# Key gathers of a graph attention kernel: two in flight instead of four

**Profiler page.** One profiled execution on the slowest core, in us unless ns is written; L12 is line 12 of the kernel. 1 busy time (PEld: TensorE's weight loads), 2 busy tenths in 40 slices (PEclk: granted clock), 3 DMA queues, 4 the chain that ended last, 5 costly groups with the idle time before them and its releaser, 6 DMA issues.

```text
span 1628.2 us, 25364 instructions
## 1 busy us (share of the span) xinstructions
PE 1477.9 (91%) x6330; PEld 879.8 (54%) x6330; DVE 922.8 (57%) x2169; ACT 221.1 (14%) x530; POOL 1010.2 (62%) x1112
## 2 busy tenths in 40 slices
PE   4988999999988997999779999968999999799996
PEld 2455555555556554666445555526555666455553
DVE  8577732334454888988868887722534443222333
ACT  1554210000010111111000022340111011000000
POOL 1488367666527777885067777606777760677673
PEclk9988999999986998899879999985999999899998
DMA  8300288898822131111078888740123111788897
GB/s 305 126 20 21 97 312 304 293 313 296 265 70 71 50 107 41 39 33 50 30 246 297 286 279 267 227 148 2 51 60 108 41 50 49 266 298 304 281 307 265
DMA packets 86808, 271.76 MB, mean 167 GB/s; under 512 B 32156, under 2 KB 32531, under 8 KB 86743
## 3 DMA queue, kind: packets, MB, share of 16 engines
q0 software_dynamic: 51072, 199.44, 38.4%
q1 hardware_dynamic: 34807, 65.62, 11.2%
q10 hardware_dynamic: 864, 5.90, 1.0%
HBM read 239.28 MB, written 31.62 MB: 166 GB/s over the span
## 4 chain that ended last, share of the span: by engine, by line
PE 68%; DVE 9%; issue 8%; POOL 7%; DMA 5%; DVEq 2%; ACT 1%; POOLq 0%; SPq 0%; PEldq 0%; ACTq 0%
PE ps L1253 15%; PE ps L1293 13%; PE ps L1226 12%; PE ps L1295 6%; PE ps L1296 5%; PE ps L1124 5%; POOL ring L488 5%; DVE zw L962 4%; PE ps L1167 2%; PE ps L1187 2%; PE ps L1170 2%; DMA ring<-rows,idxr 2%; PE ps L1074 2%; PE ps L1045 2%; PE ps L1087 1%
## 5 line engine op out<-in xcount | busy, mean ns | idle before, releaser
L1253 PE MATMUL ps<-wreg,hT 128*128 128x384 f32 x1440 | 484.3, 499 | 7.3 <-PEq L1246 6.6
L459 POOL DMA_INDIRECT ring<-rows,idxr x304 | 302.9, 996 | 211.5 <-PEq L1281 99.1
L488 POOL DMA_INDIRECT ring<-keys,idxr x312 | 332.1, 1065 | 153.3 <-issue 89.2
L1253 PEld LDWEIGHTS ps<-wreg,hT 128*128 128x128 f32 x1440 | 279.4, 195 | 200.8 <-issue 21.4
L1293 PE MATMUL ps<-ring,zw 128*128 x664 | 223.5, 495 | 14.0 <-DVE zw L1022 13.7
L1226 PE MATMUL ps<-ring,zw 128*128 x664 | 220.3, 493 | 8.6 <-DVE zw L851 8.6
L459 POOL DMA_INDIRECT ring<-rows,idx x152 | 145.3, 956 | 98.4 <-PE ps L1226 68.1
L957 DVE TENSOR_TENSOR hn<-hn,al 128x1024 f32 (+1 forms) x166 | 137.7, 830 | 119.8 <-POOL al L506 77.7
L1293 PEld LDWEIGHTS ps<-ring,zw 128*128 128x128 f32 x664 | 124.7, 191 | 107.2 <-issue 38.1
L1020 DVE TENSOR_TENSOR ring<-ring,al x166 | 159.4, 960 | 40.3 <-SPq L377 26.4
L1226 PEld LDWEIGHTS ps<-ring,zw 128*128 128x128 f32 x664 | 126.3, 192 | 97.1 <-issue 30.3
(11 more groups left out here) (185 smaller groups left out, 1224.4 us busy)
## 6 DMA issues: line engine op xcount, KB each, us to landing
wreg<-in_L_gnn_W SPq DMA_DIRECT2D x11, 2304.0 KB, 9.8
rows<-stage SPq DMA_DIRECT2D x30, 386.0 KB, 2.5
rows<-stage SPq DMA_DIRECT2D x30, 384.5 KB, 2.8
stT<-targets_row ACTq DMA_DIRECT2D x6, 960.0 KB
ring<-keys,idxr POOLq DMA_INDIRECT x312, 2.6
ring<-rows,idxr POOLq DMA_INDIRECT x304, 4.5
rows<-stT SPq DMA_DIRECT2D x10, 384.0 KB, 2.9
xs<-in_x SPq DMA_DIRECT2D x3, 1152.0 KB, 13.2
```

The lines of the kernel that those rows point to most:

```text
L459: nc.gpsimd.indirect_dma_start(ring[:, t % (2 * RING), 0:WIDTH[l]], None, rows[l], bass.IndirectOffsetOnAxis(idx[:, t:t + 1], 0)).then_inc ...
L488: nc.gpsimd.indirect_dma_start(kb[:, n % KSEMS, t % KB, 0:4], None, keys[l], bass.IndirectOffsetOnAxis(idxr[:, t:t + 1], 0)).then_inc(k_in ...
L1253: last = mm(ps[:, 2 * (nt % 2) + h, 0:HALF], hT[:, k, nt * P:(nt + 1) * P], wreg[:, r % 2, k, h * HALF:(h + 1) * HALF], start=(k == 0), st ...
```

**Starting point.**

| | us |
|---|---|
| median of three executions | 1624.23 |
| the profiled execution, its own time | 1630.08 |
| its span in the trace | 1628.2 |
| key gathers on GpSimd (312), busy | 332.1 |
| projections on TensorE (1440 matmuls), busy | 484.3 |
| layer 1: first key gather, last scores begin, last full maximum on VectorE, first row gather | 483.28, 761.25, 808.45, 817.72 |
| layer 2: first key gather, last scores begin, last turned maximum on TensorE, first row gather | 1103.76, 1342.65, 1381.34, 1386.63 |

**Computes.**

```python
xr = jnp.einsum('nd,rdf->rnf', x, W)            # 3 projections of every node
qi = xr[etype, dst] @ q
kj = xr[etype, src] @ k                          # the key of an edge
alpha = jax.nn.leaky_relu(qi + kj, 0.2)
m = jax.ops.segment_max(alpha, dst, num_segments=n_nodes)
e = jnp.exp(alpha - m[dst])
z = jax.ops.segment_sum(e, dst, num_segments=n_nodes)
msg = (e / z[dst])[:, :, None] * xr[etype, src]
out = jax.ops.segment_sum(msg, dst, num_segments=n_nodes) + b
```

**Modification.**

`KFLIGHT`, the number of semaphores that the key gathers of each attention layer go through in turn, is two in place of four. Nothing else is edited; every use of it follows.

```diff
 KB = 4 * PAIRS_STEP
 KBATCHES = 2 * NPAIR // KB
 KSEMS = 3
-KFLIGHT = 4
+KFLIGHT = 2
 assert KB % KFLIGHT == 0
```

**Effect.** Slower: a run takes 2.0% more time than it did.

With two key gathers in flight the kernel takes 1659.72 us (median of nine executions, 1654.28 to 1666.88) beside 1628.46 us (ten executions, 1624.14 to 1633.72): 1.0197 times as long, with a 95% interval of 1.0176 to 1.0217. That is some 32 us more. The profiled execution took 1665.7 us and has a span of 1663.9 us.

What follows compares the result with a forecast made beforehand. The key stage ends when VectorE and TensorE are through, so GpSimd's slower gather batches count only beyond what these can wait: +49 us in each attention layer, 1624 + 98 = 1722 us, between 1692 and 1745.

Steps and rivals of the forecast that it cites:

- the nearly even split between the layers: Both attention layers' key stages: each was predicted to end 49 us later.
- what a landing costs: GpSimd's key gathers: 3.88 us from start to going on, 3.71 in layer 2; two in flight take 3.8 and 3.7 us.
- The predicted batches: Twelve key gathers with scoring: about 24.5 us instead of 19.7 in layer 1, 22 instead of 16.6 in layer 2.
- the first two batches: GpSimd's start of each layer's key gathers: they start at once, are paced too, and add about 13 us.
- eleven periods of 4.8 us: Layer 1's batches up to the scoring at 733.39: eleven longer periods add about 51 us, scoring near 798.
- layer 2's batch of today: Layer 2's batch of twelve gathers with scoring before the change, put at 16.6 us.
- The other side: Landings visible 2.6 to 2.8 us after start: two take about 2.9 us, time stays about 1627 us; within 0.2% given 3%.
- Its rule for layer 1: VectorE, 17 of 83 pairs left at about 3.5 us each, ends near 857 instead of 808.45: +49 us.
- 78 us of later scores: Layer 2's last scores near 1421 instead of 1343, with TensorE's projections ending at 1381; row gathers start 49 us later.
- Its way of reckoning from the last scores to the end: Layer 2: after last scores near 1421, last pairs, one projection and maxima transposes; row gathers near 1436 instead of 1386.6.
- No byte moved more or less: Whole kernel: the change moves no byte more or less and leaves the later row gathers untouched.

**Why the prediction was wrong.**

The prediction said 1722 us, 98 us more, between 1692 and 1745; measured are 1659.72 us, 32 more. The direction, the place and the nearly even split between the layers were right, the size was three times too large.

**The main cause of the measured loss.** A key gather now waits for the landing of the one before the last. GpSimd stands idle 69.9 us ahead of its key gathers (27.8 and 42.1 us in the two layers, above the 0.30 us that stand ahead of each gather anyway), where it was 6.4. Nearly all of that is late landings: 64 gaps of 0.6 us and more hold 63.2 us of it, most of them behind landings of 2.6 to 4 us. The usual landing costs next to nothing, since with one gather in flight the unrolled gathers start 2.5 to 2.7 us apart and two issues fill 2.5 us. The scores come 20.2 and 36.6 us later in the two layers; 14.2 and 18.3 us of that reach the end of the stages, 32.5 in all. With the change in the first layer alone the kernel took 1.0095 times as long, in the second alone 1.0087.

**The step that failed: what a landing costs.** The prediction took 3.88 and 3.71 us from a gather's start to the next instruction, from two places in the trace, both the last gather of the loop that handles the data-dependent last batch. It then charged that to every pair of gathers of both layers. With one gather in flight the trace shows both kinds: 3.5 us between starts in that loop in layer 2, whose waits compare with values computed in registers, and mostly 2.5 to 2.7 us in the unrolled batches, which hold 156 of a layer's 168 gathers. Landings in the loop are also somewhat later by the profile, 2.8 us against 2.3 in the median of layer 2; what makes up the rest of the difference was not isolated. The predicted batches of 24.5 and 22 us were 21.1 and 20.1 us, against 19.7 and 16.9 before; the first two batches, predicted 13 us longer each time, were 5.3 us longer in layer 1 and 1.6 in layer 2 (scoring at 521.77 after a first gather at 483.49, before 516.21 after 483.28; 1152.04 after 1120.30, before 1133.94 after 1103.76). Two smaller slips do not matter beside this: eleven periods of 4.8 us are 53 us and were put at 51, and layer 2's batch of today was put at 16.6 us.

**The other side that was named.** The prediction gave 3% to an unchanged time, and named the case: a landing is visible 2.6 to 2.8 us after a start. That reading of the usual landing was the right one, but its conclusion missed the spread: the median landing of layer 2 after the change is 2.3 us, the latest on record 6.8 us. With four in flight a landing had about 5 us before anything waited for it, with two about 2.5 (an estimate, from issues 1.25 us apart). With three in flight, some 3.75 us, the kernel took 1.0024 times as long: one more gather covers most of the spread.

**What delays the late ones.** With the stored rows narrowed to 8 values the loss of a batch in layer 2 fell from 3.18 to 1.45 us, in layer 1 from 1.35 to 0.71, and TensorE's stall from 13.2 to 3.7 us. So about half of it is the bursts of row stores that run beside the gathers. The longest landings belong to the weight loads of 2304 KB: of 22 recorded landings over 5 us in the traces of all kernels tried, 20 are of gathers started from 0.8 us before to 5.2 us after one, and with narrow rows such a landing still took 6.1 us. They are few, though: of the 63.2 us, about 15 stand behind gathers started while a weight load was on its way, some 10 us each. The Trainium skill, on its page DMA: Bandwidth & Descriptors, in the section Latency and other measured facts, says that access to device memory takes 0.2 us on average but 2 us at high load and that this is the main part of a DMA's fixed cost; the traces agree in direction and go further in size, with 2.3 us in the median and 6.8 us beside a row store and a weight load. What makes the rest of the other half late stays open; no run left the weight loads out.

**Slack.** How lateness reaches the end was the second thing that the prediction had wrong, and it erred to the other side. Its rule for layer 1 was that VectorE ends 17 pairs of 3.5 us behind the twelfth scoring. With the measured scoring at 753.81 that is 813, some 5 us later than before; VectorE began its last maximum at 821.66, and the stage was 14.2 us longer. VectorE is behind GpSimd from the eighth batch on in both kernels, so each wait for scores in its first batches (10.0 us before, 25.7 after) moves its end. In layer 2 the prediction let 29 us of 78 us of later scores be absorbed; with the measured 42 us that makes 13, where 18.3 were measured. Its way of reckoning from the last scores to the end was nearly right there: by an estimate from the timelines, the last scores alone would have ended the stage about 14 us later. The 20 us for which GpSimd stands idle at the end (44 before) are mostly the two last turnings of maxima and the projection between them, not slack. What the prediction did not look for was a wait in the middle: TensorE, in its fixed order, reached the turning of one tile's maxima 13.2 us before VectorE had the tile's last pair, and then ran 72 matmuls in 25.44 us that had taken 23.22 before, at a mean granted clock of 0.92 instead of 1.00, which is in part at the lower of its two levels, 1.2 GHz. This and the late last scores are paid side by side, and the longer of the two, 18.3 us, is what the stage shows. So with the right cost of a landing the prediction's own rules would have given about 18 us for both layers, where 32.5 were measured: too high a cost was partly made good by too much slack.

**What held.** No byte moved more or less (271.76 MB in both), both layers paid about alike (predicted 49 and 49 us, measured 14.2 and 18.3), and slower was forecast at 96%. That the two layers were forecast alike is in part luck, as the rules behind it missed by 10 us in layer 1 and by 5 in layer 2.

**What to carry to other kernels.**

The number of transfers to keep in flight is set by the late landings, not by the usual one: compare the tail of the landing times, in the stage where they run and beside what else moves there, with the distance of two issues times the number in flight. The very latest need not be covered: three in flight cover 3.75 us here and brought the loss from some 32 us to 4, though single landings took 6 us. Take the price of a wait from the same code path that will pay it; a loop with computed thresholds and an unrolled run of the same instruction had 3.5 and 2.5 us here. And slack is to be looked for at every meeting point of the engines in order: idle time at a stage's end can be a chain of short steps that nothing shortens, and a wait in its middle can last longer than what the end would forgive.

**What the runs showed that was not expected.**

- A gather in the loop with register thresholds is followed up a microsecond later than an unrolled one: 3.5 us against 2.5 to 2.7 between starts with one in flight.
- With one in flight the batches of layer 1 took 35.4 us and of layer 2 33.0, with the same 2.3 to 2.4 us to a landing in the median.
- The 13.2 us for which TensorE idled in layer 2 were gathered by many small waits: the scores were 13.6 us late one batch ahead of the longest wait, which put 5.2 us on top.
- Of the recorded landings of layer 2 after the change, all nine over 3 us were beside a row store or the weight load; with narrow rows 8 of 13 had neither beside them.
